# Gathers of expert results split around the engines' barrier, and the next context's load moved to an earlier stage

### What does this kernel compute?

```python
def reference(x, ctx_1024, ...):
    x = x + _L0_xattn_ref(_layernorm(x), ctx_1024, ctx_1024, ...)   # two softmaxes, their difference
    x = x + _L0_ffn_ref(_layernorm(x), L0_ffn_gate_w, L0_ffn_w1, L0_ffn_w2, L0_ffn_w3)
    x = x + _L1_xattn_ref(_layernorm(x), ctx_1024, ctx_1024, ...)   # one softmax
    x = x + _L1_ffn_ref(_layernorm(x), L1_ffn_gate_kernel, L1_ffn_w0, L1_ffn_w1, L1_ffn_wo)
    return x

def _L0_ffn_ref(hidden_states, gate_w, w1, w2, w3):
    ...
    mult1, mult2, idx = _sparse_mixer_top2(x @ gate_w.T, JITTER_EPS)
    for e in range(E):
        w_tok = mult1 * (idx[:, 0] == e) + mult2 * (idx[:, 1] == e)
        h = jax.nn.silu(x @ w1[e].T) * (x @ w3[e].T)
        out = out + w_tok[:, None] * (h @ w2[e].T)
```

### Which lines change?

The 16 gathers of layer 0 are split. Those of batches 0 and 1 (four of 128 KB) are issued ahead of the barrier, the others behind it, as two transfers of 256 KB (batches 2 and 3) and two of 512 KB (batches 4 to 7). `y_all` is ordered by choice and then token for this, and a batch waits for the semaphore of its group. In layer 1 the gathers take two batches each: eight transfers of 256 KB in place of sixteen of 128 KB. The load of layer 1's first context, which stood among the gathers of layer 0, is issued at the start of layer 0's expert stage. At the barrier between the layers SyncE and GpSimd add to the semaphore without a drain of their queue.

```diff
 def mix(dve, n, b):
-    dve.wait_ge(Z[n]["result_in"][b], 16 * 2)
+    dve.wait_ge(Z[n]["result_in"][GROUP[n][b]], 16 * 2)
...
-            nc.vector.scalar_tensor_tensor(out=x_all[:, t, :], in0=y_all[:, 2 * QT * b + QT * e + t - QT * b, :],
+            nc.vector.scalar_tensor_tensor(out=x_all[:, t, :], in0=y_all[:, TT * e + t, :],
...
+def gather(sp, n, groups):
+    for first, end in groups:
+        for k in range(2):
+            sp.dma_start(y_all[:, k * TT + QT * first:k * TT + QT * end, :],
+                         results[k * TOK + first * NQ:k * TOK + end * NQ].rearrange("(t p) c -> p t c", p=P)
+                         ).then_inc(Z[n]["result_in"][first], 16)
+
+GROUP = ({b: b for b in range(B)} | {3: 2, 5: 4, 6: 4, 7: 4}, {b: b // 2 * 2 for b in range(B)})
+
 def ffn_sync(sp, n):
     z = Z[n]
+    if n == 0:
+        sp.dma_start(ctx_sb[:], a["ctx_1024"][0].rearrange("(t p) c -> p t c", p=P)
+                     ).then_inc(S[1]["ctx_in"], 16)
...
     for q in range(2):
         sp.wait_ge(z["rows_out"][q], 16 * ((SLOTS + 1 - q) // 2))
-    for b in range(B):
-        for k in range(2):
-            first = k * TOK + b * NQ
-            sp.dma_start(y_all[:, QT * (2 * b + k):QT * (2 * b + k + 1), :],
-                         results[first:first + NQ].rearrange("(t p) c -> p t c", p=P)
-                         ).then_inc(z["result_in"][b], 16)
-        if n == 0 and b == 0:
-            sp.dma_start(ctx_sb[:], a["ctx_1024"][0].rearrange("(t p) c -> p t c", p=P)
-                         ).then_inc(S[1]["ctx_in"], 16)
     if n == 0:
         sp.wait_ge(bias_in, 16 * 7)
+        gather(sp, 0, ((0, 1), (1, 2)))
     else:
+        gather(sp, 1, ((0, 2), (2, 4), (4, 6), (6, 8)))
...
-def next_phase(eng, k):
-    eng.drain().then_inc(phase[k], 1)
+def next_phase(eng, k, nothing_open=False):
+    if nothing_open:
+        eng.sem_inc(phase[k], 1)
+    else:
+        eng.drain().then_inc(phase[k], 1)
     eng.wait_ge(phase[k], 5)
...
     ffn_sync(sp, 0)
-    next_phase(sp, 1)
+    next_phase(sp, 1, nothing_open=True)
+    gather(sp, 0, ((2, 4), (4, 8)))
     att_sync(sp, L[1])
...
     ffn_gpsimd(pool, 0)
-    next_phase(pool, 1)
+    next_phase(pool, 1, nothing_open=True)
     att_gpsimd(pool, L[1])
```

### What does the profiler show before the change?

The page is one execution under the profiler, slowest core; times in us unless marked ns, Lnnn a source line. Parts: engine busy times, 40 slices in busy tenths (PEclk is TensorE's granted clock), DMA queues, the critical chain, the costliest instruction groups (busy, mean ns, idle before and its releaser), DMA issues.

```text
span 1162.4 us, 24846 instructions
## 1 busy us (share of the span) xinstructions
PE 1008.2 (87%) x7545; PEld 535.3 (46%) x7545; DVE 788.9 (68%) x2056; ACT 615.0 (53%) x897; POOL 433.6 (37%) x769
## 2 busy tenths in 40 slices
PE   3799999999999999983999945899999997199993
PEld 1144444444444444452666622444444444066662
DVE  4878778888888888824544437778878884544445
ACT  1167766667666767672433321476665665043341
POOL 5254544343434444224123322333445533413321
PEclk9799999999999999996999975899999999599997
DMA  3365452424242424111111133333444310111114
GB/s 88 58 171 129 99 146 39 96 39 95 39 95 41 89 48 88 27 48 60 38 42 43 42 95 57 51 54 66 92 115 105 88 31 11 32 38 42 43 44 120
DMA packets 82683, 79.77 MB, mean 69 GB/s; under 512 B 10552, under 2 KB 74560, under 8 KB 82592
## 3 DMA queue, kind: packets, MB, share of 16 engines
q1 hardware_dynamic: 71184, 45.48, 20.4%
q0 software_dynamic: 11408, 33.15, 9.9%
HBM read 28.09 MB, written 21.60 MB: 43 GB/s over the span
## 4 chain that ended last, share of the span: by engine, by line
PE 73%; DVE 11%; issue 4%; DMA 3%; POOL 3%; ACT 2%; SPq 2%; POOLq 1%; DVEq 0%; ACTq 0%
PE ps L724 15%; PE ps L755 15%; PE ps L738 13%; PE ps L1388 11%; PE ps L1408 6%; DVE row_max L943 5%; PE ps L1399 3%; PE ps L648 2%; DMA stack<-max_rows 1%; POOLq L1563 1%; DVE xn L1008 1%; PE ps L657 1%; PE ps L654 1%; DVE x_all L572 1%; PE ps L1380 1%
## 5 line engine op out<-in xcount | busy, mean ns | idle before, releaser
L943 DVE TENSOR_REDUCE row_max<-ps 128x1 f32<-128x512 f32 x768 | 501.0, 685 | 125.2 <-PE ps L738 119.2
L780 ACT ACTIVATE probs<-ps 128x1024 f32<-128x1024 f32 x384 | 393.0, 1024 | 184.6 <-PE ps L724 183.0
L738 PE MATMUL ps<-stack 96*128 96x512 bf16 x768 | 256.9, 401 | 45.2 <-DVE row_max L943 28.4
L755 PE MATMUL ps<-probs,vpad 128*32 128x256 f32 x3072 | 248.8, 392 | 0.4 <-ACT outT L773 0.3
L724 PE MATMUL ps<-stack 128*128 128x256 bf16 x1536 | 238.2, 278 | 4.0 <-DMA stack<-max_rows 4.0
L724 PEld LDWEIGHTS ps<-stack 128*128 128x128 bf16 x1536 | 120.5, 98 | 173.1 <-issue 121.1
L1388 PE MATMUL ps<-w_exp,s_rowsT 128*128 x312 | 149.5, 603 | 0.0
L1326 POOL DMA_INDIRECT results<-s_out,s_place x78 | 74.5, 955 | 199.6 <-DVE s_dest L1543 153.8
L738 PEld LDWEIGHTS ps<-stack 96*128 96x128 bf16 x768 | 76.0, 99 | 131.2 <-DVE row_max L943 103.1
L1349 ACT COPY s_hidT<-ps 128x512 f32<-128x512 f32 x78 | 45.6, 585 | 144.9 <-PE ps L1399 144.9
L755 PEld LDWEIGHTS ps<-probs,vpad 128*32 128x32 f32 x3072 | 63.6, 108 | 96.5 <-issue 66.7
(11 more groups left out here) (199 smaller groups left out, 1012.6 us busy)
## 6 DMA issues: line engine op xcount, KB each, us to landing
stack<-parts SPq DMA_DIRECT2D x192, 64.0 KB
rows_in<-zero_rows POOLq DMA_DIRECT2D x21, 520.0 KB, 5.4
w_exp<-in_L_ffn_w_dram POOLq DMA_DIRECT2D x40, 256.0 KB
stack<-parts SPq DMA_DIRECT2D x96, 96.0 KB
stack<-parts SPq DMA_DIRECT2D x192, 32.0 KB
s_rows<-rows_in SPq DMA_DIRECT2D x78, 65.0 KB, 1.8
ctx_sb<-in_ctx_dram SPq DMA_DIRECT2D x16, 256.0 KB, 3.1
w_exp<-results SPq DMA_DIRECT2D x32, 128.0 KB, 2.9
```

Of the source, the lines that this page charges most:

```text
L738: nc.tensor.matmul(maxs[t], stack[0:MROW, slot, s % 8, NK + t * P:NK + (t + 1) * P], stack[0:MROW, slot, s % 8, 0:NK], start=True, stop=Tr ...
L755: ins = nc.tensor.matmul(oacc[32 * i:32 * i + 32, f, :], vpad[:, f, pp, kt, i, :], probs[:, sp_ % 4, i, :], start=(sp_ % UNIT == 0), stop= ...
L780: nc.scalar.activation(probs[:, s % 4], score[s % 2], ACT.Exp, scale=SCALE).then_inc(z["exp_done"], 1)
L943: nc.vector.tensor_reduce(row_max[:, c2, t, s % 8:s % 8 + 1], maxs[t], axis=AX.X, op=ALU.max, negate=True).then_inc(z["mx_taken"], 1)
```

### How fast was the old version?

| what | value |
|---|---|
| time, median of 3 runs (lowest to highest) | 1165.12 us (1163.18 to 1165.52) |
| the profiled execution: its time, its span | 1164.04 us, 1162.4 us |
| busy share of the span | PE 87%, VectorE 68%, ScalarE 53%, GpSimd 37% |
| mean granted TensorE clock, share of full speed | 0.933 |
| the chain that ended last, by engine | PE 73%, VectorE 11%, issue 4%, DMA 3%, SyncE's queue 2% |
| gathers `w_exp<-results` | x32, 128.0 KB each, 2.9 us median from issue to landing |
| context loads `ctx_sb<-in_ctx_dram` | x16, 256.0 KB each, 3.1 us median from issue to landing |

### Faster or slower?

The edit hardly moved the run time (-0.48%).

The changed kernel takes 1160.4 us (median of 8 runs, 1158.13 to 1160.79) against 1165.69 us (8 runs, 1163.10 to 1168.59) beside it: a ratio of 0.9952, 95% interval 0.9938 to 0.9966, so 5.6 us less by the ratio (4.0 to 7.2). It was forecast at 1160.0 us.

A forecast was written before the change was run, and what follows sets the result against it. Every engine was taken to wait between the layers for SyncE's issuing of 16 gathers and a context load. Sum: -6.9 + 0.8 + 1.0 = -5.1 us; expected 1160.0 us, between 1157.4 and 1162.6 us, faster with chance 0.88.

The forecast's parts named there:

- The barrier was to end 6.9 us earlier: Between the layers: four gathers (about 2.0 us) ahead, no SyncE drain; barrier ends near 684.6 us instead of 691.56 us.
- This gain was to arrive whole: Behind the barrier: SyncE free about 686.7 us, before the key split; VectorE's adding had 3.8 us to spare; 6.9 us kept.
- The feared way to a slower kernel: Behind the barrier: slow large gathers delay stacking transfers some 5 us, final gathers wait 5 us more; about 1169 us.
- The early context load was to cost 0.8 us: Ahead of the expert stage's first row tile: 0.5 us of issue and perhaps as much queueing, 0.8 us paid back.
- Gathering two batches at a time at the program's end was to cost 1.0 us: At the program's end VectorE waits for two gathers of 256 KB, not 128 KB: about 1.0 us more.

### Why was the prediction right, and what it had left out?

The main cause is SyncE's issuing ahead of the barrier. TensorE and VectorE wait there for SyncE, and each of its transfers takes half a microsecond to issue. In the kernel before, 16 gathers and a context load kept TensorE waiting 9.15 us after the last expert result was stored; with four gathers ahead it is 2.04 us, 7.1 us less, of a total gain measured at 5.6 us. With all 16 gathers put back ahead of the barrier and the rest of the change kept, the wait was 8.48 us and the kernel no faster than before (ratio 1.0023, 1.0011 to 1.0035).

- The barrier was to end 6.9 us earlier: right, 7.1 us. The forecast counted SyncE alone, and this held only because two other things were taken away as well. GpSimd's drain, an instruction at the barrier that the change leaves out, takes 3.24 us once the last store has landed; with the drains of SyncE and GpSimd put back the wait was 3.30 us, released by GpSimd. And the first product needs the context, which takes 3.04 us from its issue; with that load put back among the gathers the wait was 4.13 us, released by the landing. Both were in the trace of the kernel before, hidden behind SyncE. The forecast named neither, so that its figure held is in part luck.
- This gain was to arrive whole at the first score product: right. From the first product behind the barrier to the first score product it was 19.11 us, before 19.45 us. The first four additions of VectorE waited for their gathers, off the chain; the other 28 took 11.60 us, before 11.64 us. The feared way to a slower kernel was that 1.5 MB of large gathers need 14 us behind the barrier and hold up the stacking transfers; they had landed after about 8.2 us, just ahead of the first stacking transfer. One of them kept SyncE for 1.63 us in place of the half microsecond counted, without harm. The sizes had no part in the gain: with twelve gathers of 128 KB behind the barrier the ratio was 0.9954 (0.9939 to 0.9969).
- The early context load was to cost 0.8 us, 0.5 us of issue and the rest of queueing ahead of the first row tile. The issue is there: to the second tile's transpose it takes 4.44 to 4.60 us in the kernels with the early load, 3.93 to 4.06 us in those without, 0.5 us on average. Queueing is not seen: the landing of 1.87 us that the forecast took for the first tile's is the second's, and it took 1.78 us after the change. Yet from the start of that expert stage to the first gather it is 1.0 us longer on average in the five traces with the early load than in the three without (135.24 us to 134.23 us), with the granted clock rising later in four of the five; whether the early load does that stays open, and with it the size of this term. The forecast had left out the other half: the early load hides the context's landing, 2.09 us of wait by the run that put the load back. The Trainium skill, DMA: Bandwidth & Descriptors, section "Rules for kernel authors", says to issue a transfer early and to wait on its semaphore late, so that the fixed cost overlaps; the trace agrees, with 2.09 us of the 3.04 us of landing exposed where the load stood among the gathers and none where it was early.
- Gathering two batches at a time at the program's end was to cost 1.0 us: right in kind and about in size. The first addition began 4.35 us after the first gather in place of 2.85 us, 1.5 us later (the forecast took the spacing of the issues, 0.51 us for 128 KB, as the time that the bytes need), and from that gather to the end it took 1.2 us longer; over all traces with and without such pairs the difference was 1.0 us. With single gathers the end came after 15.30 us, in place of 16.60 us, and the kernel took 1159.9 us, too close for the times alone to separate. The same section of the Trainium skill says to join many small transfers, of which those under 64 KB are mostly overhead; these had 128 KB each, and no run here gained from joining them.

The stretches that the change touches give -5.9 us in the traces: -7.1 us in the wait at the barrier, -0.3 us from there to the first score product, +0.4 us at the early load and +1.2 us at the end. The forecast was -5.1 us, the times say -5.6 us. The span of the one trace fell by 3.8 us only, since the rest of that execution was 2.1 us longer, 0.8 us of it in the expert stage with the late clock. The moved gathers alone, in the kernel before, gave -4.4 us (ratio 0.9962, 0.9947 to 0.9977) and a wait of 4.12 us, released by the context's landing; with the early load and the drains kept it was 3.30 us, and without the drains 2.04 us. By the times, the moved gathers alone and the whole change can't be told apart, since their intervals overlap.

### What carries over to other kernels?

When the engine that ends last at a barrier is made faster, list what else ends there, with its time: a drain of another engine or a transfer's landing can lie right behind it and then sets the gain, as the 3.24 us and the 3.04 us did here. Ahead of a barrier put only what the first work behind it needs, if the issuing engine has time for the rest afterwards; here SyncE had issued twelve small gathers 2.4 us before its next work came. Joining transfers shortened the issuing at the program's end (8.07 us for sixteen, 5.23 us for eight), but the first addition came 1.5 us later: keep the first group small where a consumer waits for it.

### What was not expected of the hardware?

GpSimd's drain took 3.24 us though all its stores had landed when it began (683.76 us, after a landing that ended at 683.74 us). At the barrier ahead of layer 0's expert stage its record in the kernel before is 7.63 us long, but three scatters still run in that time; 3.9 us of it lie behind the last of them (which ends at 544.22 us, the drain at 548.15 us). Gathers of 256 KB land in 4.4 us (median) where those of 128 KB issued singly land in 2.5 to 2.9 us: at the program's end the 256 KB more of the first pair of batches cost 1.5 us until the first addition, against 0.51 us of issue for each 128 KB.
